# Lookup, state-space scan and fp8 linear layer on one core: half of the weight tiles are quantized at another place, and the first rows are split from another buffer

## What was changed

Weight tiles 0 to 3 are still quantized from `hs` in the prologue, with the scaled value and the scaled size written in two separate calls (`scale_weight`, `size_weight`) at other places of ScalarE's order. Tiles 4 to 7 are read from the weight in HBM a second time, into two of the four buffers of `da`, once the scans of the last group that read them are done; ScalarE scales them behind its last exponentials and VectorE rounds them behind its last scan. Their scaled values lie in `pp` and `slot`, their sizes in `junk` and `ez`. `split_job(0)` reads `eraw` in place of ScalarE's copy `ecur`, and waits for the gather in place of the copy. TensorE's waits for rounded tiles in the prologue and ahead of the first `residual` ask for fewer tiles.

```diff
@@ -301,9 +301,13 @@
         h2o = sb("h2o", [P, GB, DIM], FP32)
         junk = sb("junk", [P, 2, DIM], FP32)
         hs, wq = s["hs"], s["wq"]
-        WSLOT = 5
-        wsum = lambda k: slot[:, k % 2, :] if k < WSLOT else yp[:, :, :].rearrange("p i t -> p (i t)")
-        wsize = junk[:, :, 0:HD].bitcast(BF16)
+        WEARLY = 4
+        whole = lambda x: x.rearrange("p i t -> p (i t)")
+        wsum = lambda k: (slot[:, k % 2, :] if k < 2 else whole(yp[:, :, :]) if k < WEARLY else
+                          slot[:, (k + 1) % 2, :] if k in (5, 6) else pp[:, :])
+        late = lambda k: da[:, (k - WEARLY) // 2, 2 * (k % 2):2 * (k % 2) + 2, :, :].rearrange("p b n t -> p (b n t)")
+        wjunk, wez = junk[:, :, 0:HD].bitcast(BF16), ez[:, :, :].bitcast(BF16)
+        wsize = lambda k: wjunk[:, k % 2, :] if k < 6 else wez[:, k % 2, :]
         slot = pb("slot", [P, 2, 2 * GT], FP32)
         pp = pb("pp", [P, 2 * GT], FP32)
         yp = pb("yp", [P, 2, GT], FP32)
@@ -318,6 +322,7 @@
          const_ok, wscaled, wq_ok, id_ok, vsum_ok, b_ready, id2_ok, rows_ok, rows_mid, rows_late) = (sem(n) for n in names)
         pool_chain, gathered, eraw = (s[n] for n in ("pool_chain", "gathered", "eraw"))
         c_loaded = [sem(f"c_loaded{c}") for c in range(NQ)]
+        w_again = [sem(f"w_again{k}") for k in range(KT - WEARLY)]
         block = ctx.enter_context(nc.Block())
         h2v = d["h2"].rearrange("(b p) c -> p b c", p=P)
         ident, wst = s["ident"], s["wst"]
@@ -355,6 +360,10 @@
 
             c_job(-1, 0)
             groups(nc.sync, body)
+            wkv = d["ffn_wT"].rearrange("(k p) n -> k p n", p=P)
+            for k in range(WEARLY, KT):
+                sp.wait_ge(scanned, GROUPS * UNITS - (6 if k < 6 else 4))
+                sp.dma_start(late(k), wkv[k]).then_inc(w_again[k - WEARLY], 16)
             h2_job(GROUPS - 1)
             sp.wait_ge(h2_stored, 16 * GROUPS)
 
@@ -382,8 +391,11 @@
                 pool.wait_ge(est_ready, ahead * 2 + (i + 1))
 
             def split_job(ahead):
-                pool.wait_ge(rows_ok, ahead + 1)
-                split(ecur[:, :, :], 0, ahead, 0)
+                if ahead == 0:
+                    pool.wait_ge(gathered, 16 * GB)
+                else:
+                    pool.wait_ge(rows_ok, ahead + 1)
+                split(ecur[:, :, :] if ahead else eraw[:, 0:GB, :], 0, ahead, 0)
 
             def rstd_job(ahead):
 
@@ -603,38 +615,55 @@
 
             def scale_weight(k):
 
-                if k < WSLOT and k >= 2:
+                if k == 3:
+                    act.wait_ge(wq_ok, 3)
+                if k >= WEARLY:
+                    act.wait_ge(w_again[k - WEARLY], 16)
+                if k in (5, 6):
+                    act.wait_ge(scanned, GROUPS * UNITS + k - 6)
+                if k == 7:
+                    act.wait_ge(wq_ok, 5)
+                nc.scalar.activation(wsum(k), late(k) if k >= WEARLY else hs[:, k, :], ACT.Copy, scale=s["winvr"][:, 0:1])
+
+            def size_weight(k):
+
+                if 2 <= k < WEARLY:
                     act.wait_ge(wq_ok, k - 1)
-                if k > WSLOT:
-                    act.wait_ge(wq_ok, k)
-                nc.scalar.activation(wsum(k), hs[:, k, :], ACT.Copy, scale=s["winvr"][:, 0:1])
-                nc.scalar.activation(wsize[:, k % 2, :], hs[:, k, :], ACT.Abs, scale=s["winvr"][:, 1:2]).then_inc(wscaled, 1)
+                nc.scalar.activation(wsize(k), late(k) if k >= WEARLY else hs[:, k, :], ACT.Abs,
+                                     scale=s["winvr"][:, 1:2]).then_inc(wscaled, 1)
 
             nc.scalar.preload_act_table_set("natural_log_exp_and_others")
             rows_out(0)
             scale_weight(0)
             et_out(0, 0)
+            act.wait_ge(const_ok, 1)
             variance_out(0)
-            for k in range(1, 4):
-                scale_weight(k)
-            act.wait_ge(const_ok, 1)
+            size_weight(0)
+            scale_weight(1)
+            size_weight(1)
+            scale_weight(2)
             et_out(0, 1)
             ct_out(0)
-            scale_weight(4)
+            size_weight(2)
             softplus(0)
+            scale_weight(3)
             act.wait_ge(zero_ok, 1)
             exp_a(0, 0)
-            scale_weight(5)
+            size_weight(3)
             u_out(0, 0)
             b_out(0)
             exp_a(0, 1)
             et_turn(0)
-            for k in range(6, KT):
+            groups(nc.scalar, body)
+            scale_weight(4)
+            size_weight(4)
+            y_out(GROUPS - 1, KT - 2)
+            for k in range(5, KT):
                 scale_weight(k)
-            groups(nc.scalar, body)
+                size_weight(k)
             nc.scalar.preload_act_table_set("sqrt_and_others")
-            for k in (KT - 2, KT - 1):
-                y_out(GROUPS - 1, k)
+            y_out(GROUPS - 1, KT - 1)
+            act.wait_ge(wq_ok, 6)
             for b in range(GB):
                 h2_sums(GROUPS - 1, b)
 
@@ -663,7 +692,7 @@
                 if k == 0:
                     pe.wait_ge(et_ok, g + 1)
                     if g == 0:
-                        pe.wait_ge(wq_ok, KT)
+                        pe.wait_ge(wq_ok, WEARLY)
                 if not (static(g, 0) and k < 2):
                     pe.wait_ge(y_read, g * KT + (k - 1))
                 for b in range(GB):
@@ -795,7 +824,7 @@
             x_job(0, 0, etn)
             u_job(0)
             b_job(0)
-            pe.wait_ge(wq_ok, WSLOT)
+            pe.wait_ge(wq_ok, 2)
             groups(nc.tensor, body)
             for u in range(UNITS - LAG, UNITS):
                 reduce_n(GROUPS - 1, u)
@@ -811,7 +840,7 @@
 
             def round_weight(k):
 
-                w, m = wsum(k), wsize[:, k % 2, :]
+                w, m = wsum(k), wsize(k)
                 dve.wait_ge(wscaled, k + 1)
                 link(nc.vector.scalar_tensor_tensor(w, m, FLOOR, w, ALU.max, ALU.add))
                 nc.vector.scalar_tensor_tensor(wq[:, k, :], m, FLOOR, w, ALU.max, ALU.subtract, reverse1=True).then_inc(wq_ok, 1)
@@ -876,8 +905,6 @@
                     scan(g, u)
                     if static(g, 0) and u < 4:
                         diagonal(u + 4)
-                    if static(g, 0) and u in (3, 4):
-                        round_weight(u + 3)
                     if u in DVE_MAX and not (last and DVE_MAX[u] == PAIRS):
                         dt_max(g * PAIRS + DVE_MAX[u], DVE_MAX[u] % 2)
                     if u in DVE_UX and not (last and DVE_UX[u] == PAIRS):
@@ -895,16 +922,18 @@
             z0 = nc.vector.memset(da[:, :, :, :, 0:1], 0.0)
             z0.then_inc(zero_ok, 1)
             variance(0)
-            for k in range(5):
+            for k in range(3):
                 round_weight(k)
             dt_max(0, 0)
             u_mul(0, 0)
-            round_weight(5)
+            round_weight(3)
             dve.wait_ge(b_ready, 1)
             dve.wait_ge(id2_ok, 1)
             for i in range(4):
                 diagonal(i)
             groups(nc.vector, body)
+            for k in range(WEARLY, KT):
+                round_weight(k)
             dve.wait_ge(y_read, GROUPS * KT)
             dve.wait_ge(mean_ready, BATCH - 2)
             for b in range(GB - 2, GB):
```

## What the kernel has to compute

```python
h = lora_down[x] @ lora_up                     # x: 64 x 128 tokens, rank 16, width 1024
h = h + attn(layernorm(h))
h = h + ffn(layernorm(h))

def attn(x, A_log, D, x_proj_w, dt_proj_w, dt_proj_b):    # state size 16
    A = -exp(A_log)
    xp = x @ x_proj_w.T
    dt_in, B, C = xp[..., :32], xp[..., 32:48], xp[..., 48:]
    dt = softplus(dt_in @ dt_proj_w.T + dt_proj_b)
    dA = exp(dt[..., None] * A)
    dBx = dt[..., None] * B[:, :, None, :] * x[..., None]
    def step(h, inp):                          # along the 128 positions
        dA_t, dBx_t, C_t = inp
        h = dA_t * h + dBx_t
        return h, einsum('bdn,bn->bd', h, C_t)
    return scan(step, 0, ...) + D * x

def ffn(x, weight, bias):                      # 1024 x 1024
    fp8_x, sx = quantize_tensorwise(x)         # one scale for all of x
    fp8_wt, sw = quantize_tensorwise(weight.T)
    return (fp8_x @ fp8_wt) * (sx * sw) + bias
```

## Where the time went without the edit

| What | Value |
|---|---|
| measured time, median of 3 runs | 2871.24 us |
| lowest and highest run | 2870.99 and 2874.71 us |
| time of the profiled execution | 2872.03 us |
| its span | 2870.2 us |
| VectorE busy | 2752.7 us (96%) |
| TensorE busy, matrix multiplies | 2643.1 us (92%) |
| GpSimd busy | 2614.7 us (91%) |
| ScalarE busy | 2246.0 us (78%) |
| scans on VectorE (L826) | x1024, 2265 ns each |
| multiplies on GpSimd (L419) | x512, 4559 ns each |
| matrix multiplies into `slot` (L656) | x8192, 406 ns each |

### Profiler output for the unedited kernel

How to read it: one execution, slowest core, us unless ns; L and a number is a source line. 1 busy time by engine, 2 the same in 40 slices (tenths; PEclk the granted TensorE clock), 3 DMA queues, 4 the chain that set the end, 5 groups by cost and what they waited for, 6 DMA issues and landing times. The chain is left out here.

```text
span 2870.2 us, 49383 instructions
## 1 busy us (share of the span) xinstructions
PE 2643.1 (92%) x20084; PEld 1889.2 (66%) x20114; DVE 2752.7 (96%) x1591; ACT 2246.0 (78%) x3970; POOL 2614.7 (91%) x907
## 2 busy tenths in 40 slices
PE   3798999999998999999999989899999999996999
PEld 1576767767676767677666767676767767673554
DVE  6999999999999999999999999999999999997998
ACT  4668796978788787969787887878796978756886
POOL 6799999999999999999999999999999999894564
PEclk9999999999999999999999999999999999997999
DMA  6002020201001020202010110202020201005776
GB/s 146 1 2 89 2 89 2 85 6 60 31 19 72 2 89 2 89 2 89 2 60 31 45 45 2 89 2 89 2 89 2 88 2 60 30 1 206 270 271 228
DMA packets 43731, 178.41 MB, mean 62 GB/s; under 512 B 7208, under 2 KB 9008, under 8 KB 35312
## 3 DMA queue, kind: packets, MB, share of 16 engines
q1 hardware_dynamic: 30480, 138.97, 12.8%
q10 hardware_dynamic: 10976, 35.75, 3.7%
q0 software_dynamic: 2048, 0.53, 0.6%
HBM read 106.53 MB, written 67.63 MB: 61 GB/s over the span
## 5 line engine op out<-in xcount | busy, mean ns | idle before, releaser
L419 POOL TENSOR_TENSOR s_hs<-s_hs,cbc 128x2048 f32<-128x2048 f32 x512 | 2313.0, 4559 | 78.5 <-DVE s_hs L826 75.2
L826 DVE TENSOR_TENSOR_SCAN s_hs<-da,slot 128x1024 f32<-128x1024 f32 x1024 | 2254.8, 2265 | 24.9 <-PE slot L656 18.6
L518 ACT ACTIVATE da<-dtt,s_aneg 128x508 f32<-128x508 f32 x2048 | 1284.2, 706 | 28.9 <-DVE s_hs L826 27.0
L656 PE MATMUL slot<-diag,u_tok 64*128 64x256 f32 x8192 | 1175.0, 406 | 101.0 <-DVE s_hs L826 94.9
L687 PE MATMUL yp<-s_ident,s_hs 128*128 128x128 f32 x8192 | 1123.0, 281 | 9.6 <-POOL s_hs L419 8.6
L687 PEld LDWEIGHTS yp<-s_ident,s_hs 128*128 128x128 f32 x8192 | 888.0, 142 | 308.2 <-issue 255.6
L656 PEld LDWEIGHTS slot<-diag,u_tok 64*128 64x128 f32 x8192 | 715.6, 188 | 376.0 <-DVE s_hs L826 187.8
L454 ACT ACTIVATE ez<-pp,knee 128x1024 f32<-128x1024 f32 x64 | 71.0, 1109 | 248.9 <-PE pp L695 248.9
L980 POOL TENSOR_TENSOR h_bias<-h_in,bias 128x1024 f32<-128x1024 f32 x64 | 150.1, 2347 | 120.9 <-DVE o L1117 97.1
L538 ACT ACTIVATE diag<-id,bmat 128x64 f32<-128x64 f32 x960 | 234.9, 334 | 0.0
L1055 PE MATMUL acc<-s_wq,qt 128*128 128x512 bf16 x994 | 231.0, 381 | 1.7 <-issue 0.2
(11 more groups left out here) (152 smaller groups left out, 1327.2 us busy)
## 6 DMA issues: line engine op xcount, KB each, us to landing
cbc<-c_scratch SPq DMA_DIRECT2D x64, 1024.0 KB, 4.6
h_scratch<-h2o SPq DMA_DIRECT2D x16, 2048.0 KB, 6.7
out_h<-o SPq DMA_DIRECT2D x63, 512.0 KB, 2.9
h_in<-h_scratch ACTq DMA_DIRECT2D x60, 512.0 KB, 3.9
s_hs<-in_ffn_wT ACTq DMA_DIRECT2D x8, 512.0 KB, 9.2
h_in<-h_scratch SPq DMA_DIRECT2D x4, 512.0 KB, 5.2
s_eraw<-in_lora_down,s_idx POOLq DMA_INDIRECT x64, 4.3
s_wst<-part SPq DMA_DIRECT2D x6, 129.5 KB
```

The lines of the kernel that those rows point to most:

```text
L419: nc.gpsimd.tensor_tensor(h, h, cbc[:, 4 * n:4 * n + 4, :].rearrange("p n (b t) -> p b n t", b=GB), ALU.mult).then_inc(p_ready, 1)
L518: m = nc.scalar.activation(da[:, gi % NDA, :, i, 1:SEQ], dtt[:, (k // 2) % 2, k % 2, :].rearrange("p (b t) -> p b t", b=GB)[:, :, 1:SEQ], ...
L656: m = nc.tensor.matmul(to[:, :, half * HALF:(half + 1) * HALF], ut[rows, (k // 2) % 2, 2 * pr + half, (k % 2) * P:(k % 2 + 1) * P], diag[r ...
L826: nc.vector.tensor_tensor_scan(hs[:, u % NHS, :], da[:, (u // 2) % NDA, 2 * (u % 2):2 * (u % 2) + 2, :, :].rearrange("p b n t -> p (b n t) ...
```

## Forecast, written ahead of the run

VectorE's scans, nearly unbroken from about 96 to 2580 us with GpSimd almost as full, were taken as the bound; 3 + 7.1 + 1.7, about 12 us, and 0 at the end gave 2859.3 us, range 2855.5 to 2865.0 us.

## Measured

Change in run time: -0.46%.

| | before | after |
|---|---|---|
| median of 5 runs each | 2870.99 us | 2857.78 us |
| lowest and highest | 2868.54 and 2874.71 us | 2856.94 and 2861.23 us |
| ratio, 95% interval | | 0.9954 [0.994, 0.9969] |
| profiled execution, its span | 2872.03 us, 2870.2 us | 2861.23 us, 2859.4 us |
| VectorE's first instruction of the scan stage | 33.14 us | 33.42 us |

The change takes 13.2 us off, 0.46%. The profiled execution of after is the slowest of its five; so its rows serve to show where things moved, and the size of the gain is read from the medians.

A forecast was written before the change was run, and what follows sets the result against it.

The forecast's parts named there:

- the gap between the first scans: VectorE rounding tile 6 from 77.60 us, then idle 4.69 us, next scan at 84.76 us: 7.1 us, plus 1.7 us for tile 7.
- a wait for TensorE: Of tile 7's 2.4 us, some 0.7 us comes back as waiting for a product still at the slow rate.
- An earlier start of the scans becomes an earlier end of them: VectorE scans nearly without a break from about 96 to 2580 us, so an earlier start ends earlier by as much.
- The late part: Behind the last scan, four tiles cost VectorE 9.8 us against 12.55 us idle; ScalarE's scaling mostly fits; counted as 0.
- The rival in the forecast: Late reads or ScalarE stalls slip the end some 10 us, GpSimd eats the earlier start: 2877 us; slower by over 0.2%: 0.03.
- The prologue: Work ahead of the first scan: 1.4 + 0.9 + 0.8, about 3 us gained at that scan.
- the first split without a copy: Split began at 34.80 us behind ScalarE's copy; GpSimd's constants were ready about 1.4 us earlier, so 1.4 us gained.
- two places where ScalarE stood behind a weight tile: Second copy into et_next at 45.77 us (input ready about 44.9), first softplus step at 49.60 us (product ended 48.71): 0.9 + 0.8 us.

## Afterwards

### Why the prediction was right, and which terms of it were mis-sized

The forecast was 2859.3 us, faster by some 12 us of 2871; measured were 2857.78 us and 13.2 us. Sign, cause and range held.

**The main cause is the gap between the first scans.** In the kernel before, VectorE rounded weight tile 6 behind the scan of unit 3, then stood idle for 4.69 us because ScalarE had put the scaling of tile 7 ahead of the next exponentials, and then rounded tile 7 too. ScalarE had itself been idle for 13.96 us ahead of tile 7, since it needed tile 6 rounded first. With only these two tiles moved behind the last scans, and the prologue left as it was, the kernel took 2860.42 us beside 2870.43 us: 10.0 us of the 13. The forecast for this part was 8.8 us: 7.1 us for the rounding of tile 6 and the wait, and 1.7 us for tile 7, whose rounding took 2.4 us of which 0.7 us was expected back as a wait for TensorE. The traces bear out the places: the scan of unit 7 began 9.2 us earlier from the start of the stage, and the last scan ended 10.6 us earlier. Where in the later groups the extra microsecond arose was not traced.

**An earlier start of the scans becomes an earlier end of them.** That was the premise, from VectorE scanning nearly without a break up to 2580 us. The shift lasted: in the two profiled executions of the changed kernel the scan of unit 9 of the first group began 12.0 and 13.1 us earlier from the start of the stage than in the kernel before, and the last scan ended 11.8 and 14.1 us earlier. The scan stage, from its first instruction to the barrier, fell from 2567.37 us to 2557.18 and 2554.89 us in the two executions of the changed kernel.

**The late part costs next to nothing, because it fits into idle time.** Forecast was 0 us, from 9.8 us of rounding against 12.55 us of idle VectorE. With the late part left out (tiles 4 to 7 not quantized at all) the kernel took 2857.44 us, and with it 2857.96 us on the same chip. The variant without it began its scan stage 0.35 to 0.53 us later, so up to about 1 us of cost (an estimate from these two differences) stays possible. With 9.8 us more of rounding behind the last scan it took 2863.75 us, 6.0 us more than the changed kernel and not 9.8: VectorE's idle time ahead of its first row sum, 4.62 us before, was used up. The rival in the forecast, reads that land late and hold up the end by 10 us for a time of 2877 us, did not come (its own terms, the whole earlier start lost and 10 us added, give 2881 us): ScalarE waited 5.59 us for the first tile, but at 2559 us, while its next task at the end was due only at 2578.51 us.

**The prologue gave about 3 us, as forecast, but not by the terms of the forecast.** The kernel with only tiles 6 and 7 moved took 2860.42 us and the whole change 2857.78 us, 2.6 us less. The terms were 1.4 us for the first split without a copy and 0.9 + 0.8 us for two places where ScalarE stood behind a weight tile. One gain was missed and one did not show in the time, so that the sum came out near 3 us is in part luck.

- The missed one: taking weight tiles 4 and 5 out of the prologue also freed VectorE. In the kernel before its rows were (timeline, ScalarE and VectorE)

```profile
60.23 1.22 DVE L817 SCALAR_TENSOR_TENSOR s_wq<-junk,yp 128x1024 bf16<-128x1024 bf16 x1
60.32 0.22 ACT L529 ACTIVATE bmat<-pp 128x64 f32<-128x64 f32 x1 [0.48 <-PE pp L737]
...
61.36 2.58 DVE L870 TENSOR_TENSOR diag<-id,bmat 128x512 f32<-128x512 f32 x4
```

  The diagonals' input was ready at 60.54 us and they began at 61.36 us, behind the rounding of tile 5. In the changed kernel `bmat` ends at 57.74 us and they begin at 57.78 us. That is 0.8 us more, and it brings the first scan 3.86 us forward, counted from the start of the stage, where the forecast had 3.

- The one that did not show: the 1.4 us of the split arrive at the first scan, but the measured time does not show them. With the split put back behind ScalarE's copy, the first scan came 1.37 us later and the kernel took 2857.48 us, no more than the changed kernel (2857.78 and 2857.96 us). Where they went is shown only in part. In one execution of the changed kernel the scan of unit 9 was only 0.39 us ahead of that variant's, because a matrix product that the next steps wait for took 1.06 us at the lower TensorE clock and 0.60 us in that variant; in another it was 1.47 us ahead, so the whole gain was still there, and the last scan's end nevertheless only 0.2 us. Between this variant and the one with only tiles 6 and 7 moved lie 2.9 us (2860.42 - 2857.48): those are the order of the prologue's work and the tiles 4 and 5 taken out of it, and they were 2.49 us at the first scan.

**The clock behind that.** Windows of the changed kernel, one row each 2 us (length, then busy us and instructions of TensorE, weight loads, VectorE, ScalarE, GpSimd, then granted clock, DMA share, GB/s), first its profiled execution, then its second one:

```profile
80.00:82.00 2.00, 2.00 (x8) 1.10 (x7) 1.80 (x1) 2.00 (x4) 2.00 (x1) 0.50 0.12 4
82.00:84.00 2.00, 2.00 (x13) 1.51 (x13) 1.64 (x3) 0.20 (x1) 2.00 (x1) 0.76 0.00 0
```

```profile
80.00:82.00 2.00, 2.00 (x15) 1.45 (x13) 2.00 (x2) 1.99 (x4) 2.00 (x1) 0.86 0.11 4
82.00:84.00 2.00, 2.00 (x18) 1.53 (x16) 2.00 (x3) 0.00 (x0) 2.00 (x1) 1.00 0.00 0
```

Before this place the granted clock had stood at 0.50 (1.2 GHz), from 65.9 us on in the first execution and from 73.7 us on in the second, while TensorE worked with pauses behind each scan; it rose to 1.00 (2.4 GHz) at 83.0 and 80.6 us, once TensorE had no more pauses. One and the same program got there more than 2 us apart, and VectorE's waits behind it were 1.13 us in the one and 0.29 us in the other. The forecast had put 0.7 us on such waits. The Trainium skill, "TensorE: Matmul & The Clock Gate", section "What's actually happening", says that the array has these two rates, that activity lifts it to the upper one, and that the point of the switch varies from run to run because the monitor's window runs on its own. The two places of the switch here, 2.4 us apart for one program, agree. By that rule a gain of a microsecond or so just ahead of the switch can be lost in one execution and kept in another, as it was by unit 9 here.

**What stays open.** The last scan's end lies 20.4 us ahead of the barrier in the kernel before and 22.0 us in both profiled executions of the changed kernel. 1.5 us of it are the last 16 matrix multiplies, 1.97 us long before and 3.46 and 3.48 us after. Windows of the two kernels over that place, before, then after:

```profile
2586.00:2588.00 2.00, 1.52 (x14) 1.52 (x15) 0.00 (x0) 0.00 (x0) 0.43 (x1) 1.00 0.00 0
```

```profile
2576.00:2578.00 2.00, 2.00 (x11) 2.00 (x10) 1.97 (x2) 0.00 (x0) 0.00 (x0) 0.50 0.00 0
```

It is the clock again: both kernels fall to the lower rate in the pauses of these last multiplies, and in the kernel before it was back at 1.00 ahead of the last 16. Without the late part they took 1.97 us in one kernel and 2.57 us in another, and with the late part, but the first split behind the copy, 2.69 us. So the late part is not needed for some slowing and does not always bring 3.5 us; whether it has a share, or only the moment at which the stage ends decides, these runs do not tell.

### What to carry to other kernels

Look at both ends of a long saturated stretch. Work that stands in its start-up, on the chain that the bottleneck engine waits for, costs its full length, and the same work behind the stretch costs next to nothing up to the idle time there, even if its input has to be read a second time. Read how much of that idle time is left afterwards, since the next microsecond put there may show in full. And do not count on each of several small gains on a start-up chain: one that ends at an engine still on its lower clock may be waited away again, and not in every execution. Where two engines share a buffer for side work, look for a wait of each for the other, as between ScalarE and VectorE here: it can hold up the main work of both.

### What the runs showed of the hardware

- TensorE's granted clock: in two executions of the changed kernel it was 0.50 from 65.9 to 83.0 us and from 73.7 to 80.6 us of the span, and it fell again in a pause in group 0: behind a wait of 3.84 us for GpSimd at 131.48 us, eight multiplies into the output tile took 1.97 us in place of 1.09 us.
- A granted clock of 1.00 that the windows print early in a span is to be checked against durations. In the kernel before they print 1.00 from 62 to 78 us, yet eight multiplies into `slot` took 2.08 us there, as they do at 0.50 in the changed kernel; at a real 1.00 they take 1.13 us.
- VectorE's product of two SBUF operands into `diag` takes 0.67 us alone. One that meets GpSimd's 4.82 us multiply takes 2.83 us, and ends 0.56 us behind it (timeline of after, all engines):

```profile
65.97 4.82 POOL L431 TENSOR_TENSOR s_hs<-s_hs,cbc 128x2048 f32<-128x2048 f32 x1 [2.34 <-DVE s_hs L855]
...
68.52 2.83 DVE L899 TENSOR_TENSOR diag<-id,bmat 128x512 f32<-128x512 f32 x1
```

  The scans and the roundings, which take one operand from PSUM, show no such thing: 1.22 us for a rounding beside a running GpSimd multiply and 1.22 us without one. The Trainium skill, "GPSIMD Engine Reference", section "Specifications", says that GpSimd shares its SBUF interfaces with VectorE and that instructions of VectorE with two SBUF inputs contend for them; the trace agrees. It fits that the late rounding stood beside the last GpSimd multiply and took 1.20 us an instruction, no longer than elsewhere.
